# Nine experts in 14 blocks of 128 inner units in place of 18 of 96, with the router's shares spread from three bf16 parts

## The chip, the cores and the metric

The kernel runs on one core of one Trainium2 chip. The metric is the device time of one execution in microseconds, as the median of several runs. Times below are in us unless marked ns.

## The reference, cut to what matters

A small vision tower works on 32 images of 36 tokens, 192 channels wide (1152 tokens in all). Its first feed-forward layer is a mixture of experts: every token goes through a shared expert with weight 1 and through the best two of eight routed experts, weighted by their scores. An expert is two 192 x 192 products with a squared ReLU between them. The kernel computes all nine experts for all tokens; a share of zero drops an expert.

```python
shared = _mlp(x, w_fc_sh, w_proj_sh)     # _mlp: square(relu(x @ wfc)) @ wproj
scores = jax.nn.sigmoid(logits)          # logits = xf @ router_w.T
_, idx = jax.lax.top_k(scores + balance_bias, K)      # K = 2 of E = 8
tw = jnp.take_along_axis(scores, idx, axis=-1)
tw = tw / (tw.sum(-1, keepdims=True) + 1e-20)
combine = (jax.nn.one_hot(idx, E, dtype=tw.dtype) * tw[..., None]).sum(1)
h = jnp.square(jax.nn.relu(jnp.einsum('nc,ech->neh', xf, w1)))
y = jnp.einsum('neh,ehc->nec', h, w2)
routed = jnp.einsum('nec,ne->nc', y, combine)
return shared + routed.reshape(Bx, Tx, Cx)
```

## The kernel before

The whole tower is one program of nine stages, each made of blocks; at the end of a block all engines meet before the next one starts. Activations stand with channels on partitions: 192 channels are 2 chunks of 96 partitions (`KC`, `CP`), and tokens run along the free dimension in 3 chunks of 384 (`NCH`, `CH`). Data and matrix products are float32; the program writes each float32 matmul of this stage as one call, and the trace shows two TensorE instructions for each.

The stage `l0_ffn` has three blocks:

- `layer_norm` (lines 109 to 193). SyncE issues the loads of the stage at its start, in the order router weights, balance bias, w1, w2. VectorE normalizes three token chunks into `xn` (line 169); after them `beside` (line 886) copies 8 columns of the identity into `pick`, with which a matmul later spreads one expert's shares over 96 partitions.
- `route` (lines 778 to 871). TensorE makes the logits (line 894), ScalarE the sigmoid (811), VectorE picks the best two of eight in small steps that each wait for the one before (820 to 864), TensorE turns the shares from tokens on partitions to experts on partitions in 9 transposes (803), and VectorE copies them from PSUM (867) into `comb_t`.
- the experts (lines 902 to 980), for each token chunk `c` and expert `e`: `first` makes the expert's 192 hidden values, as two groups of 96 with two chunks of contraction each (4 matmuls, line 913), and a fifth matmul spreads its shares over 96 partitions (916; none for the shared expert). ScalarE applies the ReLU to both groups at once (950, 96 x 768). VectorE multiplies by the shares (969) and by the ReLU's output again (972), or squares only, for the shared expert (974). `second` adds the expert's output into two PSUM banks over all nine experts (4 matmuls, line 928). After a chunk VectorE adds the sum to `h` (977).

TensorE's order is `first(c, 0)`, then for each `e`: `first(c, e + 1)`, `second(c, e)`. So the path from the end of `first(e)` over ScalarE and VectorE to `second(e)` has `second(e - 1)` and `first(e + 1)` as cover. At the end of a chunk, `second(c, 8)` is followed by the next chunk's `first(c, 0)` and `first(c, 1)`.

Of the kernel before, what the change touches and what calls it, by code (L numbers as in the profile page):

```python
# [8 lines left out]
BF16 = mybir.dt.bfloat16  # L9
# [6 lines left out]
C = 192  # L16
# [62 lines left out]
def build(nc, a, out):  # L79
# [11 lines left out]
    with ctx:  # L91
# [686 lines left out]
        def route(name, group, top_n, logits, balance, comb_t):  # L778
# [7 lines left out]
            with ExitStack() as st:  # L786
# [6 lines left out]
                rtot = sb(st, name + "_rtot", [128, tiles])  # L793
                made, scored, stepped, combined, turned = (S("route_logits"), S("route_scored"), S("route_stepped"),
                                                           S("route_combined"), S("route_turned"))
                with nc.Block() as block:
                    @block.tensor
                    def _(pe):
                        pe.wait_ge(loaded(group).sem, loaded(group).total)
                        logits(pe, made)  # L800
                        pe.wait_ge(combined.sem, combined.at(1))
                        for i in range(tiles):
                            last = pe.transpose(ps[:8, 1 + i // 3, i % 3 * 128:(i % 3 + 1) * 128], comb[:, i, :],
                                                ident[:, :])
                        last.then_inc(turned.sem, 1)
# [13 lines left out]
                    def _(dve):  # L819
                        dve.memset(choice[:, :, :], 3 * NEG).then_inc(stepped.sem, 1)  # L820
# [36 lines left out]
                        else:  # L857
# [6 lines left out]
                        dve.tensor_tensor(comb[:, :, :], comb[:, :, :], bc(rtot[:, :].unsqueeze(2), [128, tiles, 8]),  # L864
                                          ALU.mult).then_inc(combined.sem, 1)
                        dve.wait_ge(turned.sem, turned.at(1))
                        dve.tensor_copy(comb_t[:, :].rearrange("p (b t) -> p b t", b=3), ps[:8, 1:4, :CH])
# [6 lines left out]
        def l0_ffn():  # L874
            with ExitStack() as st:
                w1 = sb(st, "moe_w1", [CP, E8 + 1, KC, C])
                w2 = sb(st, "moe_w2", [CP, E8 + 1, KC, C])
                wr = sb(st, "moe_router", [CP, KC, E8])
                bal = sb(st, "moe_balance", [128, E8])
                comb_t = sb(st, "moe_comb_t", [E8, T])  # L880
                pick = sb(st, "moe_pick", [E8, E8, CP])
                r = sb(st, "moe_r", [CP, 2, KC, CH])
                rc = sb(st, "moe_rc", [CP, KC, CH])
                hid = sb(st, "moe_hid", [CP, 2, KC, CH])
                def beside(dve):
                    dve.tensor_copy(pick[:, :, :], bc(ident[:E8, :E8].unsqueeze(2), [E8, E8, CP]))
                loads = (("router", ((wr[:, :, :], a["moe_router"]), (bal[:, :], a["moe_balance"]))),
                         ("moe", ((w1[:, :, :, :], a["moe_w1"]), (w2[:, :, :, :], a["moe_w2"]))),)
                layer_norm(h, xn, "ln1", loads=loads, also_dve=beside)
# [7 lines left out]
                route("r0", "router", 2, logits, bal[:, :], comb_t)  # L897

                NE = E8 + 1
                hidden, relued, shared_out, weighted, summed, added = (  # L900
                    S("moe_hidden"), S("moe_relued"), S("moe_rc_made"), S("moe_weighted"), S("moe_summed"), S("moe_added"))
                with nc.Block() as block:
                    @block.tensor
                    def _(pe):
                        pe.wait_ge(loaded("moe").sem, loaded("moe").total)

                        def first(c, e):
                            n = c * NE + e
                            if after_first(n - 1 if e else n):
                                pe.wait_ge(weighted.sem, weighted.at(n - 1 if e else n))  # L910
                            for m in range(KC):
                                for k in range(KC):
                                    last = pe.matmul(ps[:CP, 2 * (e % 2) + m, :CH], w1[:, e, k, m * CP:(m + 1) * CP],
                                                     xn[:, k, bass.ds(c * CH, CH)], start=k == 0, stop=k == KC - 1)
                            if e < E8:
                                last = pe.matmul(ps[:CP, 6 + e % 2, :CH], pick[:, e, :], comb_t[:, bass.ds(c * CH, CH)],
                                                 start=True, stop=True)
                            last.then_inc(hidden.sem, 1)

                        def second(c, e):  # L920
                            n = c * NE + e
                            pe.wait_ge(weighted.sem, weighted.at(n + 1))
                            if e == 0:
                                if after_first(c):
                                    pe.wait_ge(added.sem, added.at(c))
                            for m in range(KC):
                                for k in range(KC):
                                    last = pe.matmul(ps[:CP, 4 + m, :CH], w2[:, e, k, m * CP:(m + 1) * CP],
                                                     hid[:, e % 2, k, :], start=e == 0 and k == 0,
                                                     stop=e == NE - 1 and k == KC - 1)  # L930
                            last.then_inc(summed.sem, 1)

                        def chunk(c):
                            first(c, 0)
                            for e in range(NE):
# [1183 lines left out]
```

## Time and profile before

| what | us |
|---|---|
| median of 3 runs (4489.12 to 4490.82) | 4489.63 |
| the profiled execution, its own time | 4495.26 |
| its span, first to last instruction | 4493.5 |
| TensorE busy in the span | 4078.9 (91%) |
| VectorE busy | 3499.5 (78%) |
| the stage's normalization block | 349.0 to 365.4 |
| its routing block | 365.4 to 381.7 |
| its experts' block | 381.7 to 547.8 |

The stage takes about 199 us of the span. The layers behind it, a 16-layer recurrence above all (from about 1255 us on), take most of the rest. In the views, PE is TensorE's matmuls, PEld its weight loads, DVE is VectorE, ACT ScalarE, POOL GpSimd. A row of grouped instructions has line, engine, operation, output and inputs, shape, count, then busy us and mean ns, then the idle time of the engine before them. For matmuls a shape such as 96\*128 is contraction rows by output columns, and 96x384 the moving operand. A timeline row begins with start and length; a run of one engine's equal instructions is merged into one row with its count. A row of a stretch gives its length, busy us (and instructions) of PE, PEld, DVE, ACT, POOL, the granted TensorE clock as a share of 2.4 GHz, the DMA engines' share and GB/s.

### The profile page before, as it was taken

What the parts mean: (1) busy time and instruction counts of PE and PEld (TensorE: products, weight loads), DVE (VectorE), ACT (ScalarE), POOL (GpSimd) and SP (SyncE); (2) the same over time, 40 slices, a digit from 0 to 9 for tenths busy, and PEclk for the clock granted to TensorE, in tenths of its full rate; (3) what the DMA queues carried; (4) which work ended last, traced back from release to release, by engine and by line L of the source; (5) the groups of instructions that cost most, each with busy time, mean ns of one, the idle gap of its engine ahead of it and who ended that gap; (6) DMA issues with size and microseconds to landing.
All of it is one profiled execution on the core that took longest, in us unless ns stands there. A gap on an engine that the chain in (4) does not pass through costs nothing. (4 is left out here: it accounts for less than half of the span.)

```text
span 4493.5 us, 46256 instructions
## 1 busy us (share of the span) xinstructions
PE 4078.9 (91%) x15540; PEld 2541.0 (57%) x15540; DVE 3499.5 (78%) x3524; ACT 2771.2 (62%) x5175; POOL 2936.4 (65%) x1494
## 2 busy tenths in 40 slices
PE   6879999989869999999999999999999999999978
PEld 3665485778645555555555555555555555555533
DVE  2563342433159999999999999999999999999971
ACT  1341132123247877878877878878778788787741
POOL 1000000000039999999999999999999999999960
PEclk8878978766869999999999999999999999999996
DMA  2001000000022232322322323223223233232210
GB/s 64 1 1 24 8 1 26 1 19 1 1 98 90 104 121 91 125 100 91 135 91 100 125 91 116 110 90 134 91 93 130 92 109 117 90 128 98 85 50 8
DMA packets 51719, 342.64 MB, mean 76 GB/s; under 512 B 19911, under 2 KB 29808, under 8 KB 34908
## 3 DMA queue, kind: packets, MB, share of 16 engines
q1 hardware_dynamic: 51484, 339.69, 20.6%
q8 instruction: 126, 2.06, 0.2%
q14 instruction: 109, 0.89, 0.1%
HBM read 336.42 MB, written 3.24 MB: 76 GB/s over the span
## 5 line engine op out<-in xcount | busy, mean ns | idle before, releaser
L1701 POOL TENSOR_TENSOR m_hid<-m_hid,m_bcs 128x864 f32<-128x864 f32 x1024 | 2039.2, 2016 | 140.5 <-DVE m_hid L1693 74.0
L1693 DVE TENSOR_TENSOR_SCAN m_hid<-ps,m_hid 128x864 f32<-128x864 f32 x1024 | 1950.2, 1941 | 14.8 <-ACT ps L1612 6.2
L1612 ACT ACTIVATE ps<-m_dt,m_a_neg 128x280 f32<-128x280 f32 x3072 | 1339.9, 484 | 493.6 <-DVE m_hid L1693 490.2
L1723 PE MATMUL ps<-m_hid,ident 128*128 128x512 f32 (+1 forms) x4096 | 1591.0, 528 | 7.7 <-POOL m_hid L1701 7.7
L1723 PEld LDWEIGHTS ps<-m_hid,ident 128*128 128x128 f32 x4096 | 771.3, 190 | 684.3 <-issue 515.6
L1679 POOL TENSOR_TENSOR m_hid<-m_dtu,m_bcs 128x864 f32<-128x864 f32 x448 | 896.0, 2018 | 288.2 <-DVE m_dtu L1544 288.2
L277 POOL MEMSET at_v<- 108x2244 f32 x3 | 5.9, 1967 | 825.9 <-POOLq L121 825.9
L1618 PE MATMUL ps<-m_proj,ident 80*128 80x288 f32 x1152 | 373.9, 424 | 99.1 <-DVE m_hid L1659 34.1
L1670 DVE TENSOR_TENSOR m_hid<-m_dtu,ps 128x864 f32<-128x864 f32 x384 | 386.4, 1034 | 4.9 <-PE ps L1618 4.9
L1618 PEld LDWEIGHTS ps<-m_proj,ident 80*128 80x128 f32 x1152 | 199.4, 190 | 270.7 <-issue 220.9
L1463 DVE SCALAR_TENSOR_TENSOR m_cv<-ps,m_w_conv,m_cv 128x280 f32<-128x280 f32 (+2 forms) x576 | 251.5, 492 | 21.3 <-ACT m_cv L1449 16.7
L1612 ACT ACT_TABLE_LOAD x174 | 223.2, 1283 | 49.5 <-DVE m_hid L1693 47.2
L1749 PE MATMUL ps<-m_dt,m_w_now 128*96 128x288 f32 x768 | 199.8, 410 | 42.8 <-ACT m_proj L1510 40.3
L1420 PE MATMUL ps<-m_hn,m_w_gate 96*128 96x288 f32 (+2 forms) x1024 | 219.5, 368 | 16.1 <-DVE m_hid L1670 16.0
L1420 PE MATMUL ps<-m_hn,m_w_in 96*128 96x288 f32 (+2 forms) x1024 | 221.6, 371 | 11.2 <-DVE m_hn L1411 3.4
L1420 PEld LDWEIGHTS ps<-m_hn,m_w_gate 96*128 96x128 f32 x1024 | 171.2, 192 | 71.0 <-issue 49.9
L1420 PEld LDWEIGHTS ps<-m_hn,m_w_in 96*128 96x128 f32 x1024 | 174.4, 195 | 62.2 <-issue 37.1
L1659 DVE TENSOR_TENSOR m_hid<-m_dtu,ps 128x864 f32<-128x864 f32 x192 | 195.0, 1043 | 5.6 <-PE ps L1618 3.5
L1749 PEld LDWEIGHTS ps<-m_dt,m_w_now 128*96 128x96 f32 x768 | 120.0, 163 | 127.8 <-issue 75.2
L1521 PE MATMUL ps<-m_proj,m_w_dt 48*128 48x288 f32 (+2 forms) x512 | 117.5, 370 | 43.6 <-DVE m_hn L1411 42.9
L354 PEld LDWEIGHTS ps<-at_v,at_pt 108*108 108x108 f32 x1056 | 154.9, 245 | 0.0
L354 PE MATMUL ps<-at_v,at_pt 108*108 108x17 f32 (+1 forms) x1056 | 153.4, 302 | 0.0
(258 smaller groups left out, 4456.7 us busy)
## 6 DMA issues: line engine op xcount, KB each, us to landing
m_bcs<-bc_rows SPq DMA_DIRECT2D x128, 2304.0 KB, 11.9
m_w_next<-in_m_w_scan SPq DMA_DIRECT2D x16, 313.5 KB, 9.1
m_w_in<-in_m_w_in SPq DMA_DIRECT2D x16, 288.0 KB, 3.4
m_w_gate<-in_m_w_in SPq DMA_DIRECT2D x16, 288.0 KB, 14.5
patches<-in_patches SPq DMA_DIRECT2D x6, 576.0 KB, 6.6
moe_w<-in_moe_w SPq DMA_DIRECT2D x2, 1296.0 KB, 11.0
f_w<-in_f_w SPq DMA_DIRECT2D x4, 576.0 KB, 4.8
bc_rows<-m_proj SPq DMA_DIRECT2D x64, 36.0 KB, 1.5
```

What stands on the lines that cost most here:

```text
L354: last = pe.matmul(ps[:TW, 6 + half, col:col + VW], pt[:, e // 3, e % 3, :], v_all[:, t, head, :], start=True, stop=True)
L1420: last = pe.matmul(o, w[:, k, j * 128:(j + 1) * 128], hn[:, A % 2, k, t], start=first and k == 0, stop=k == KC - 1, skip_group_check=True)
L1463: last = dve.scalar_tensor_tensor(o, images(wide(WB)[:, j * Q4:(j + 1) * Q4])[:, :, :N - s], w_conv[:, j, 3 - s:4 - s], o, ALU.mult, ALU.add)
L1612: last = act.activation(d[:, :, 1:], images(dt[:, Q % 2, j, :])[:, :, 1:], ACT.Exp, scale=a_neg[:, j, n:n + 1])
L1618: pe.matmul(ps[:, WB + ROW_BANK[n], :Q4], bc(ident[:PR, row:row + 1], [PR, 128]), proj[:, Q % 2, :], start=True, stop=True).then_inc(shown ...
L1659: dve.tensor_tensor(hid[:, n, :, :], dtu[:, Q % 2, :, :], row_of(Q, n), ALU.mult).then_inc(early_driven.sem, 1)
L1670: dve.tensor_tensor(hid[:, n, :, :], dtu[:, Q % 2, :, :], row_of(Q, n), ALU.mult).then_inc(late_driven.sem, 1)
L1679: pool.tensor_tensor(hid[:, n, :, :], dtu[:, Q % 2, :, :], bc(bcs[:, Q % 2, n:n + 1, :], [128, JC, Q4]), ALU.mult).then_inc(driven_pool.se ...
L1693: dve.tensor_tensor_scan(v, wide(DECAY + 2 * (n % 2)), v, 0.0, ALU.mult, ALU.add).then_inc(scanned.sem, 1)
L1701: pool.tensor_tensor(hid[:, n, :, :], hid[:, n, :, :], bc(bcs[:, Q % 2, ST + n:ST + n + 1, :], [128, JC, Q4]), ALU.mult).then_inc(read_out ...
L1723: last = pe.matmul(wide(YB)[:, lo:hi], ident[:, :], v[:, lo:hi], start=False, stop=n == ST - 1, skip_group_check=True)
L1749: last = pe.matmul(ps[:CP, WB + m, :Q4], w_now[:, j, m * CP:(m + 1) * CP], yz(Q)[:, j, :], start=j == 0, stop=j == JC - 1)
```

## The change

The hidden units of the nine experts, 9 x 192 = 1728, are laid side by side and padded with 64 zero units to 1792 = 14 blocks of 128. A block may hold units of two experts. Per token chunk there are 14 turns in place of 9, and the turns run on over the chunks' ends: the next chunk's first block is made before the last block's `second`.

- `first`: 2 matmuls of 96 x 128 (contraction by columns), and one bf16 matmul that spreads the shares: `pick` (96 x 128, ones at the places of the block's experts) times `stacked` (96 x 384).
- `stacked` holds each share three times: as a bf16 part, the bf16 of what is left, and what is left then, in rows 0, 32 and 64, with a row of ones for the shared expert. The three add up to the float32 share. `route` makes the parts in six VectorE operations after the last multiply, transposes 96 columns a time in place of 8, and copies 96 rows, as bf16.
- `second`: 2 matmuls of 128 x 96. ReLU and the two multiplies work on 128 x 384; the shared expert has no form of its own any more.
- A new table `moe_pick` (96 x 1792, float32, 672 KB) is loaded between the balance bias and w1, within the group that the router waits for; GpSimd converts it to bf16 in the normalization block. VectorE's copy at line 886 is gone. w1 and w2 grow from 1296 KB each to 1344 KB.

```diff
 def route(...):            # stacked=None added to its arguments
+                    parts = sb(st, name + "_parts", [128, tiles, CP])
+                    rest = sb(st, name + "_rest", [128, tiles, 8])
+                    short = sb(st, name + "_short", [128, 2, tiles, 8], BF16)
...
+                                last = pe.transpose(ps[:CP, block_of, col:col + 128], parts[:, i, :], ident[:, :])
...
+                            dve.memset(parts[:, :, :], 0.0).then_inc(stepped.sem, 1)
+                            dve.wait_ge(stepped.sem, stepped.next())
+                            dve.memset(parts[:, :, 8:9], 1.0)
                         dve.memset(choice[:, :, :], 3 * NEG).then_inc(stepped.sem, 1)
...
+                            last.then_inc(stepped.sem, 1)
+                            dve.wait_ge(stepped.sem, stepped.next())
+                            dve.tensor_copy(short[:, 0, :, :], comb[:, :, :]).then_inc(stepped.sem, 1)
+                            dve.wait_ge(stepped.sem, stepped.next())
+                            dve.tensor_copy(parts[:, :, 0:8], short[:, 0, :, :])
+                            dve.tensor_tensor(rest[:, :, :], comb[:, :, :], short[:, 0, :, :],
+                                              ALU.subtract).then_inc(stepped.sem, 1)
+                            dve.wait_ge(stepped.sem, stepped.next())
+                            dve.tensor_copy(short[:, 1, :, :], rest[:, :, :]).then_inc(stepped.sem, 1)
+                            dve.wait_ge(stepped.sem, stepped.next())
+                            dve.tensor_copy(parts[:, :, 32:40], short[:, 1, :, :])
+                            dve.tensor_tensor(parts[:, :, 64:72], rest[:, :, :], short[:, 1, :, :],
+                                              ALU.subtract).then_inc(combined.sem, 1)
+                            dve.wait_ge(turned.sem, turned.at(1))
+                            dve.tensor_copy(stacked[:, :].rearrange("p (b t) -> p b t", b=3), ps[:CP, 1:4, :CH])
...
 def l0_ffn():
+            BLOCKS = -(-(E8 + 1) * C // 128)
...
-                def beside(dve):
-                    dve.tensor_copy(pick[:, :, :], bc(ident[:E8, :E8].unsqueeze(2), [E8, E8, CP]))
+                def beside(pool):
+                    pool.wait_ge(loaded("router").sem, loaded("router").total)
+                    pool.tensor_copy(pick[:, :, :], pick_f[:, :, :])
+                loads = (("router", ((wr[:, :, :], a["moe_router"]), (bal[:, :], a["moe_balance"]),
+                                     (pick_f[:, :, :], a["moe_pick"]))),
+                         ("moe", ((w1[:, :, :], a["moe_w1"]), (w2[:, :, :], a["moe_w2"]))),)
...
+                        def first(c, j):
+                            n = c * BLOCKS + j
+                            cols = slice(c * CH, (c + 1) * CH)
+                            if n >= 2:
+                                pe.wait_ge(shares_used.sem, shares_used.at(n - 1))
+                            for k in range(KC):
+                                pe.matmul(ps[:, n % 4, :CH], w1[:, k, j * 128:(j + 1) * 128], xn[:, k, cols],
+                                          start=k == 0, stop=k == KC - 1)
+                            pe.matmul(ps[:, 6 + n % 2, :CH], pick[:, j, :], stacked[:, cols],
+                                      start=True, stop=True).then_inc(hidden.sem, 1)
+
+                        def second(c, j):
+                            pe.wait_ge(weighted.sem, weighted.at(c * BLOCKS + j + 1))
+                            if j == 0 and c:
+                                pe.wait_ge(added.sem, added.at(c))
                             for m in range(KC):
+                                last = pe.matmul(ps[:CP, 4 + m, :CH], w2[:, j, m * CP:(m + 1) * CP], hid[:, j % 2, :],
+                                                 start=j == 0, stop=j == BLOCKS - 1)
                             last.then_inc(summed.sem, 1)
+                        blocks = [(c, j) for c in range(NCH) for j in range(BLOCKS)]
+                        first(*blocks[0])
+                        for n, (c, j) in enumerate(blocks):
+                            if n + 1 < len(blocks):
+                                first(*blocks[n + 1])
+                            second(c, j)
...
+                            act.activation(r[:, n % 2, :], ps[:, n % 4, :CH], ACT.Relu).then_inc(relued.sem, 1)
...
+                            dve.tensor_tensor(rc[:, :], r[:, n % 2, :], ps[:, 6 + n % 2, :CH],
+                                              ALU.mult).then_inc(shares_used.sem, 1)
+                            dve.wait_ge(shares_used.sem, shares_used.at(n + 1))
...
+                            dve.tensor_tensor(hid[:, n % BLOCKS % 2, :], rc[:, :], r[:, n % 2, :],
+                                              ALU.mult).then_inc(weighted.sem, 1)
+                            if n % BLOCKS == BLOCKS - 1:
+                                c = n // BLOCKS
+                                dve.wait_ge(summed.sem, summed.at(n + 1))
+                                hc = h[:, :, c * CH:(c + 1) * CH]
+                                dve.tensor_tensor(hc, hc, ps[:CP, 4:6, :CH], ALU.add).then_inc(added.sem, 1)
```

## Rows read from the trace of the kernel before

**Rows 1.** Stretches of the experts' block: length, busy by engine, clock, DMA.
```profile
381.70:385.60 3.90, 3.84 (x6) 1.81 (x7) 0.00 (x0) 0.00 (x0) 0.00 (x0) 0.50 0.02 4
385.60:546.60 161.00, 161.00 (x475) 73.06 (x473) 50.47 (x53) 21.77 (x27) 0.00 (x0) 1.00 0.00 0
```

**Rows 2.** Grouped instructions of the experts' block, two matmul lines.
```profile
L913 PE MATMUL ps<-xn,moe_w 96*96 96x384 f32 x216 | 76.3, 497 | 1.7 <-PEq L796 1.7
...
L916 PE MATMUL ps<-moe_comb_t,moe_pick 8*96 8x384 f32 x48 | 21.1, 520 | 0.0
```

**Rows 3.** Who waited for whom in the experts' block: us, times, longest.
```profile
ACT moe_r L950 <- PE ps L916: 133.4, 24, 13.6
```

**Rows 4.** Timeline of one expert's turn, three engines.
```profile
390.76 2.82 PE L928 MATMUL ps<-moe_hid,moe_w 96*96 96x384 f32 x8
...
396.09 0.88 PE L916 MATMUL ps<-moe_comb_t,moe_pick 8*96 8x384 f32 x2
396.90 2.82 PE L928 MATMUL ps<-moe_hid,moe_w 96*96 96x384 f32 x8
...
397.00 0.81 ACT L950 ACTIVATE moe_r<-ps 96x768 f32<-96x768 f32 x1 [5.34 <-PE ps L916]
...
397.84 0.95 DVE L969 TENSOR_TENSOR moe_rc<-moe_r,ps 96x768 f32<-96x768 f32 x1 [4.20 <-ACT moe_r L950]
...
398.83 0.95 DVE L972 TENSOR_TENSOR moe_hid<-moe_rc,moe_r 96x768 f32<-96x768 f32 x1
```

**Rows 5.** Timeline of TensorE in a later two-product layer.
```profile
728.71 1.13 PE L1020 MATMUL ps<-f_hs,f_w 128*96 128x384 f32 x3
729.68 7.91 PE L1009 MATMUL ps<-xn,f_w 96*128 96x384 f32 x24
```

**Rows 6.** Timeline of TensorE in an attention layer, bf16 before float32.
```profile
637.54 0.76 PE L333 MATMUL ps<-masks,ident_bf 108*108 108x324 bf16 x4
638.13 0.51 PE L362 MATMUL ps<-ident,at_o 108*96 108x108 f32 x2
```

**Rows 7.** Grouped instructions of other stages, nearest to the new shapes.
```profile
L1277 DVE TENSOR_TENSOR f_hid<-f_g,ps 128x384 f32<-128x384 f32 x12 | 6.7, 555 | 39.7 <-ACT f_g L1264 39.7
...
L396 ACT ACTIVATE at_v<-ps 108x384 f32<-108x384 f32 x11 | 5.4, 490 | 23.0 <-PE ps L305 23.0
...
L152 PEld LDWEIGHTS ps<-ident,ln_rstd 128*96 128x96 f32 x18 | 3.8, 280 | 0.7 <-DVE ln_rstd L165 0.7
```

**Rows 8.** Timeline of TensorE and VectorE at the end of the experts' block.
```profile
541.43 5.32 PE L928 MATMUL ps<-moe_hid,moe_w 96*96 96x384 f32 x16
...
546.79 0.95 DVE L977 TENSOR_TENSOR h<-h,ps 96x768 f32<-96x768 f32 x1 [3.37 <-PE ps L928]
```

**Rows 9.** Timeline of normalization's end and routing's end.
```profile
363.90 0.95 DVE L169 TENSOR_TENSOR xn<-ln_d,ps 96x768 f32<-96x768 f32 x1 [0.33 <-PE ps L152]
364.77 0.54 DVE L886 COPY moe_pick<-ident 8x768 f32<-8x768 f32 x1
...
377.70 0.23 DVE L864 TENSOR_TENSOR r_comb<-r_comb,r_rtot 128x72 f32<-128x72 f32 x1
...
377.99 2.08 PE L803 MATMUL ps<-ident,r_comb 128*8 128x128 f32 x9 [4.55 <-DVE r_comb L864]
380.11 1.35 DVE L867 COPY moe_comb_t<-ps 8x1152 f32<-8x1152 f32 x1 [2.18 <-PE ps L803]
```

**Rows 10.** The page's costliest GpSimd group, from the recurrence.
```profile
L1701 POOL TENSOR_TENSOR m_hid<-m_hid,m_bcs 128x864 f32<-128x864 f32 x1024 | 2039.2, 2016 | 140.5 <-DVE m_hid L1693 74.0
```

**Rows 11.** DMA issues of w1 and w2: count, KB each, us from issue to landing.
```profile
moe_w<-in_moe_w SPq DMA_DIRECT2D x2, 1296.0 KB, 11.0
...
DMA to landing us min/median/max: 8.7/11.0/13.2
```

**Rows 12.** Stretches of that later layer and of an attention layer.
```profile
722.00:760.00 38.00, 36.66 (x113) 19.44 (x114) 2.27 (x4) 6.96 (x12) 0.00 (x0) 1.00 0.00 0
...
600.00:620.00 20.00, 20.00 (x141) 18.92 (x140) 8.08 (x9) 6.44 (x10) 0.00 (x0) 0.50 0.00 1
```

More of the change, by code:

```diff
@@ L775, in _, with route @@
                     sp.wait_ge(stored.sem, 16)
-        def route(name, group, top_n, logits, balance, comb_t):
+        def route(name, group, top_n, logits, balance, comb_t, stacked=None):
             tiles = T // 128
@@ L896, in logits @@
                     last.then_inc(made.sem, 1)
-                route("r0", "router", 2, logits, bal[:, :], comb_t)
-                NE = E8 + 1
-                hidden, relued, shared_out, weighted, summed, added = (
+                route("r0", "router", 2, logits, bal[:, :], None, stacked)
+                hidden, relued, shares_used, weighted, summed, added = (
                     S("moe_hidden"), S("moe_relued"), S("moe_rc_made"), S("moe_weighted"), S("moe_summed"), S("moe_added"))
@@ L905, in _ @@
                         pe.wait_ge(loaded("moe").sem, loaded("moe").total)
[L907 to L910, printed above, removed]
-                            for m in range(KC):
[L912 to L930, printed above, removed]
-                            last.then_inc(summed.sem, 1)
@@ L933, in chunk @@
-                        def chunk(c):
-                            first(c, 0)
-                            for e in range(NE):
-                                if e + 1 < NE:
-                                    first(c, e + 1)
-                                second(c, e)
-                        chunk(0)
-                        for c in range(1, NCH):
-                            chunk(c)
+                        def first(c, j):
[8 more added lines that the diff above has]
+                                      start=True, stop=True).then_inc(hidden.sem, 1)
@@ L952, in _ @@
-                        chunk(0)
-                        for c in range(1, NCH):
-                            chunk(c)
+                        for n in range(NCH * BLOCKS):
+                            act.wait_ge(hidden.sem, hidden.at(n + 1))
+                            if n >= 2:
+                                act.wait_ge(weighted.sem, weighted.at(n - 1))
+                            act.activation(r[:, n % 2, :], ps[:, n % 4, :CH], ACT.Relu).then_inc(relued.sem, 1)
                     @block.vector
@@ L984, in l0_ffn @@
+                for s in (hidden, relued, shares_used, weighted, summed):
+                    s.raised(BLOCKS * NCH)
                 added.raised(NCH)
@@ L2009, in attention_masks, with moe_pick @@
     return np.ascontiguousarray(np.tile(m, (1, 1, 3)))
+def moe_pick():
+    t = np.zeros((CP, (E8 + 1) * C + 64), np.float32)
+    for e in range(E8):
+        for part in range(3):
+            t[32 * part + e, e * C:(e + 1) * C] = 1.0
+    t[E8, E8 * C:(E8 + 1) * C] = 1.0
+    return t.reshape(CP, -1, 128)
 def rope_tables():
```

80 lines of the change are left out of this document (31 added, 49 removed).

## The prediction, made before the changed kernel ran

> **What bounds the stage now.** I read first the stretches of the stage. In the experts' block TensorE is busy all the time: 161.00 of 161.00 us behind a cold start, where VectorE has 50.47 and ScalarE 21.77 [rows 1]. A busy PE alone proves little, so I went on to the waits: the longest chain of waits in the block is ScalarE's for TensorE's last matmul of `first`, 133.4 us over 24 turns [rows 3]. The other engines wait for TensorE, and not the other way round. The timeline of one turn confirms it: one `second` starts at 390.76 and the next at 396.90, so a turn with a routed expert takes 6.14 us, and ReLU and the two multiplies end at 398.83 + 0.95 = 399.78 [rows 4], while the `second` that needs them starts at 396.90 + 6.14 = 403.04: 3.3 us spare. What the block costs is what TensorE is given to do.
>
> **The unit.** A float32 matmul is two instructions: 108 calls of `first` show as 216 [rows 2]. Twenty-four instructions with 384 moving columns run 7.91 us, the last of them 0.49, so they start (7.91 - 0.49) / 23 = 0.3226 us apart, with 96 rows and 128 columns of weights; the last three of 128 x 96 before them start at 728.71, and 728.71 + 3 x 0.3226 = 729.68 is just where the others begin: same pace, and nothing lost between the two forms [rows 5]. So a float32 matmul costs 0.645 us, whether it fills 96 or 128 rows and columns of the array, and fewer, fuller matmuls are pure gain. A turn of 6.14 us is 16 x 0.3226 = 5.16 for eight matmuls and 0.98 for the spreading one. Two of its passes would be 0.645; the other 0.335 is at its two edges, about 0.17 at each, where the next weights aren't loaded under the running pass. What sets it apart is that it contracts 8 rows where its neighbours contract 96 [rows 2, 4]. The Trainium skill has a rule for it: "TensorEngine Tiling (Array Packing)", Tiling Modes, Key Properties, says that a change of tiling mode drains the array. The trace agrees in this place, and by the rule 24 x 0.335 = 8.0 us of the block are drains that end with the change, as `stacked` has 96 rows like its neighbours.
>
> **The experts' block, term by term.** Before: 24 x 6.14 + 3 x 5.16 = 162.8, plus the cold start. From 381.70 to 385.60 the clock is at 0.50 (1.2 GHz) [rows 1], which loses half of the 3.84 busy us, 1.9: together 164.7.
>
> - Passes: 42 turns x 4 matmuls x 2 x 0.3226 = 108.4.
> - Spreading in bf16: one instruction a matmul, as four of them with 324 columns show as four. They last 0.76 together, and the float32 one behind them starts 0.59 after the first, so one takes at most 0.59 / 4 = 0.147 and the switch to float32 costs nothing that shows [rows 6]. Scaled to 384 columns: 0.175 at most; half a float32 matmul's instruction, 0.161, at least. I take 0.17, so 7.1. The switch from float32 to bf16 at equal rows stands in no row; it is bounded by nothing, as in the other direction, and by the 0.335 of both edges, 14.1. I take nothing, the nearest row being that with equal contraction rows.
> - Cold start: 1.9 as before; the routing block in front is the same quiet one.
> - The chain behind `first` is hidden: ReLU starts 0.10 after the following pass begins [rows 4], takes 0.49, then 0.03, a multiply of 0.555 [rows 7], 0.04 [rows 4], another 0.555: 1.77, and 0.06 to TensorE (as from 377.93 to 377.99 [rows 9]). The cover is a whole turn, 8 x 0.3226 + 0.17 = 2.75 from one `second` to the next. Spare: 0.9 where 3.3 was. Removed cover would cost 1.8 a turn.
> - Chunk ends, new: VectorE must now add the chunk's sum to `h` before it weights the next chunk's first block, and TensorE's next-but-one group is that block's `second`. From the last `second`'s start: 4 x 0.3226 = 1.29 to the next pass; 0.20 until VectorE starts (0.16 to the end of the pass, 541.43 + 5.32 = 546.75, and 0.04) and 0.95 [rows 8], then 0.03 + 0.555 + 0.04 + 0.555, 0.06 to TensorE and 0.16 for a weight load that is no longer hidden: 3.84, where a turn gives 2.75. Stall 1.1, twice: 2.2. Behind VectorE's wait stand the two multiplies of the next block, for which `second` waits; ScalarE runs ahead. Bounds: nothing, if the add came in time, and the 2.2.
> - The end: the last `second` has only one `second` (1.29) as cover for 1.83 + 0.16: 0.7. Before, the last two ran as 16 instructions without a gap [rows 8].
>
> Sum: 108.4 + 7.1 + 1.9 + 2.2 + 0.7 = 120.3. Against 164.7 that is -44.4.
>
> **Normalization and routing.** VectorE's copy at line 886 ends the block at 365.31, the work before it at 364.85 [rows 9]: -0.46. GpSimd's conversion takes its place only if it ends later. The table's DMA is issued within the first us of the block, so at about 350, ahead of w1 and w2. These two landed 8.7 and 13.2 after their issue [rows 11]: 4.5 for 1296 KB in a running stream, and 4.2 before. So 672 KB lands at about 350 + 4.2 + 2.3 = 356.5 if the queue serves in order, and at 350 + 4.2 + 11.7 = 365.9 if only when all 3360 KB have. GpSimd takes 2016 ns for 864 elements of two inputs, 2.33 ns each [rows 10], so for 1792 of one input at most 4.2: done by 360.7, which VectorE's work hides, or by 370.1, and then the block ends 5.2 later. I take the first. w1 and w2 are there at about 366, and wanted at 381.7.
>
> After the last multiply of the router six operations follow in four dependent steps. A step of this size is 0.23 [rows 9] and 0.04 to the next on the engine [rows 4]; the two that wait for nothing add between nothing and as much, I take half: 4 x 0.27 + 2 x 0.13 = 1.3, from 1.1 to 1.6. The two memsets of `parts` stand ahead of VectorE's wait for the sigmoid, with TensorE's 36 logit instructions and ScalarE as cover: nothing; without it 864 x 1.35 / 1152 = 1.0. The transposes' pace is (2.08 - 0.42) / 8 = 0.21 [rows 9], set by 128 moving columns at 1.2 GHz; 96 columns of weights in place of 8 change it only if the load doesn't hide: from nothing to 9 x 0.28 = 2.5 [rows 7]. I take 0.2, for the first load. The copy stays at 1152 elements a partition, 1.35. Together -0.46 + 1.3 + 0.2 = +1.0.
>
> **The sum.** -44.4 + 1.0 = -43.4. The profiled execution took 4495.26 (a span of 4493.5 and 1.8 around it) and would take 4451.9. It is 5.6 above the median of the runs, so the median goes to 4489.63 - 43.4 = 4446.2. Later stages keep their work; how the clock's steps fall in them varies from run to run already, within the runs' spread of 1.7.
>
> **Rivals.** (a) The table is late: GpSimd ends at 370.1, and routing starts 5.2 later than I say: 4451.4. For it: it shares SyncE's queue with 2.6 MB; against: w1 landed 4.5 before w2, as in a queue that serves in order [rows 11]. 8 in 100.
> (b) The bf16 spreading drains the array: +14.1, so 4460. For it: 0.17 at each edge of the old one; against: [rows 6]. 7 in 100.
> (c) Slower than before: the clock. Stalls at chunk ends and a shorter cover leave TensorE at 1.2 GHz in the block. Then a turn takes 5.5, the block 42 x 5.5 + 0.7 = 231.7 in place of 164.7, and the whole 4489.63 + 67 + 1 = 4558. It decides from 87 us of the block at 1.2 GHz on, since half of such time is lost. For it: an attention layer is granted 0.50 over 20.00 us in which PE is busy throughout; against: the later layer keeps 1.00 over 38 us with the same passes and 1.34 us of waits between them [rows 12]. 3 in 100. The Trainium skill speaks for this rival in "TensorE: Matmul & The Clock Gate", A second HAM failure mode: psum-queue depth-cycling, where short idles between groups, with banks used in turn, make the clock swing; the later layer, which also takes its banks in turn, shows none of it.
> (d) The chain of ScalarE and VectorE isn't hidden: a turn takes as long as the chain. At 1.8 it can't matter; from 2.75 on it sets the turn, and from 3.8 on (164.7 less 4.8 of ends and cold start, over 42) nothing is won. With a turn of 3.0, say, 42 x 0.25 = 10.5 are lost: 4456.7. 2 in 100.
>
> **Chances.** My forecast 80, (a) 8, (b) 7, (c) 3, (d) 2. The bounds alone give 4443 (no stalls at chunk ends, cheaper steps) to 4449 (transposes that don't hide); with (a) and the runs' spread 4441 to 4455 leaves out (b), (c) and the outer part of mine. A measurement of this kernel can tell 0.2%, 9 us, from no change: faster by more 0.95, within 0.01, slower by more 0.04.
>
> **What would show it.** Right: 336 float32 and 42 bf16 instructions in the experts' block, a `second` every 2.75 us, PE idle twice by about 1.1 and once by 0.7, the block some 120 us long with the clock at 1.00 behind its first 4 us; VectorE's new steps over 1.3 us; GpSimd's copy done before VectorE's last normalizing multiply. Wrong: gaps at the bf16 pass's edges, a turn longer than 2.8, the clock at 0.50 inside the block, or routing that starts behind GpSimd.

## The result, and the profile after

The changed kernel took 4443.66 us, median of four runs (4440.25 to 4444.94), beside 4490.23 for the kernel before (four runs, 4489.12 to 4497.97): ratio 0.9887, interval 0.9871 to 0.9903 (the two medians alone would give 0.9896). The median falls inside the range I gave, but the ratio, put on the time before that I started from, does not: 0.9887 x 4489.63 = 4438.9, 7.3 below the forecast of 4446.2 and 2.1 below the low end of the range. The whole interval of the ratio, 4431.7 to 4446.1 on that time, lies just below the forecast. The profiled execution took 4444.94, a span of 4443.2.

**By stage, not by total.** I cut the traces where the normalizations begin: everything ahead of the changed stage, the changed stage, the three stages behind it (an attention layer, the two-product layer of [rows 12], the next attention layer), and the rest. First a second trace of the kernel before (taken later, `before_again` below), then the kernel after; of each the changed stage and the three behind it (a table of all parts stands below). Columns: stretch, its length, busy time (and instructions) of PE, PEld, DVE, ACT, POOL, granted clock, DMA share, GB/s.

```profile
344.36:539.63 195.27, 185.37 (x591) 91.83 (x592) 63.02 (x99) 27.39 (x34) 0.00 (x0) 0.95 0.06 14
539.63:950.29 410.66, 387.63 (x2169) 295.77 (x2169) 151.94 (x207) 103.44 (x160) 4.03 (x3) 0.75 0.04 10
```
```profile
344.11:496.17 152.06, 139.55 (x490) 81.93 (x490) 62.41 (x139) 26.25 (x49) 1.67 (x1) 0.92 0.09 23
496.17:901.74 405.57, 382.95 (x2169) 293.84 (x2169) 152.02 (x207) 103.54 (x160) 4.03 (x3) 0.76 0.04 10
```

The changed stage gives 195.27 - 152.06 = 43.2; I had forecast 43.4. The three stages behind it have the same instructions in both kernels, engine by engine, and yet they are 410.66 - 405.57 = 5.1 us shorter. The rows show where: PE's busy time falls by 387.63 - 382.95 = 4.7, while DVE and ACT stay within 0.1. The same matmuls ran more of their time at the higher clock (0.76 in place of 0.75 on the mean). Added up from the traces' records of the granted clock, the three stages spent 201.4 us at 0.50 before and 191.2 after; what is lost at 0.50 is half of that time, and half of the 10.2 us between them is the 5.1. That is the gain I had left out.

**The experts' block.** Two stretches, to be held against [rows 1]:

```profile
373.87:379.76 5.89, 5.89 (x10) 3.06 (x11) 1.11 (x2) 0.49 (x1) 0.00 (x0) 0.50 0.00 0
379.76:494.80 115.04, 113.28 (x369) 61.22 (x367) 47.32 (x84) 20.16 (x41) 0.00 (x0) 1.00 0.00 1
```

The cold start (the stretch at 0.50 with which the block begins) lasts 5.89 us where it lasted 3.90, and the rest stays at 1.00. Its grouped matmul lines, which answer to [rows 2], show two instructions for a float32 matmul and one for bf16, 336 and 42 as forecast:

```profile
L945 PE MATMUL ps<-xn,moe_w 96*128 96x384 f32 x168 | 63.9, 503 | 1.7 <-PEq L800 1.7
L955 PE MATMUL ps<-moe_hid,moe_w 128*96 128x384 f32 x168 | 61.4, 487 | 1.8 <-DVE moe_hid L985 1.8
L947 PE MATMUL ps<-moe_stacked,moe_pick 96*128 96x384 bf16 x42 | 14.1, 335 | 0.0
```

The waits (us in total, times, longest): ScalarE still waits for TensorE, as in [rows 3], and TensorE for VectorE three times only.

```profile
ACT moe_r L972 <- PE ps L947: 107.0, 42, 12.7
...
PE ps L955 <- DVE moe_hid L985: 1.8, 3, 0.6
```

One turn, beside [rows 4]: from one `second` at 382.51 to the next at 385.26 is 2.75. The bf16 pass begins at 385.10 and the float32 one behind it 0.16 later, the pace of a pass; no gap at either edge.

```profile
382.51 1.46 PE L955 MATMUL ps<-moe_hid,moe_w 128*96 128x384 f32 x4
...
383.81 1.46 PE L945 MATMUL ps<-xn,moe_w 96*128 96x384 f32 x4
383.83 0.56 DVE L985 TENSOR_TENSOR moe_hid<-moe_rc,moe_r 128x384 f32<-128x384 f32 x1
...
385.10 0.33 PE L947 MATMUL ps<-moe_stacked,moe_pick 96*128 96x384 bf16 x1
...
385.26 0.49 PE L955 MATMUL ps<-moe_hid,moe_w 128*96 128x384 f32 x1
```

A chunk's end: the add to `h` stands ahead of the next block's multiplies, and `second` starts 419.03 - (418.06 + 0.16) = 0.81 later than it could.

```profile
416.96 0.95 DVE L991 TENSOR_TENSOR h<-h,ps 96x768 f32<-96x768 f32 x1 [2.37 <-PE ps L955]
...
418.06 0.33 PE L947 MATMUL ps<-moe_stacked,moe_pick 96*128 96x384 bf16 x1
...
419.03 0.56 PE L955 MATMUL ps<-moe_hid,moe_w 128*96 128x384 f32 x1 [0.65 <-DVE moe_hid L985]
```

**Normalization and routing**, beside [rows 9]: GpSimd's copy and VectorE's last normalizing multiplies; then routing's last operations.

```profile
350.88 1.67 POOL L918 CAST moe_pick<-moe_pick_f 96x1792 bf16<-96x1792 f32 x1 [314.88 <-DMA moe_pick_f<-in_moe_pick]
355.62 1.81 DVE L169 TENSOR_TENSOR xn<-ln_d,ps 96x768 f32<-96x768 f32 x2 [0.33 <-PE ps L152]
...
368.46 0.23 DVE L875 TENSOR_TENSOR r_comb<-r_comb,r_rtot 128x72 f32<-128x72 f32 x1
...
369.74 0.22 DVE L893 TENSOR_TENSOR r_parts<-r_rest,r_short 128x72 f32<-128x72 f32 x1
370.02 2.16 PE L811 MATMUL ps<-ident,r_parts 128*96 128x128 f32 x9 [5.82 <-DVE r_parts L893]
```

The copy is done at 350.88 + 1.67 = 352.55, five us ahead of the multiplies' end at 355.62 + 1.81 = 357.43. Its table had landed 5.9 us after the issue, w1 and w2 12.5 at the median (11.0 in [rows 11]): the transfers landed in the order of their issue.

### The profile page after: what moved, and what is told of

The parts are those of the page before. It is cut to its first block and busy times, and to the rows that moved or that the text cites. A ratio compares the mean times of both kernels' runs of the same rounds, so it can differ in the third digit from the quotient of the medians.

```text
span 4443.2 us, 46204 instructions
## 1 busy us (share of the span) xinstructions
PE 4026.6 (91%) x15438; PEld 2525.4 (57%) x15438; DVE 3498.9 (79%) x3564; ACT 2776.0 (62%) x5190; POOL 2939.1 (66%) x1495
## 5 line engine op out<-in xcount | busy, mean ns | idle before, releaser
L1430 PE MATMUL ps<-m_hn,m_w_in 96*128 96x288 f32 (+2 forms) x1024 | 221.4, 371 | 10.3 <-DVE m_hn L1421 3.4
## 6 DMA issues: line engine op xcount, KB each, us to landing
moe_w<-in_moe_w SPq DMA_DIRECT2D x2, 1344.0 KB, 12.5
```

The source lines that it names most:

```text
L1430: last = pe.matmul(o, w[:, k, j * 128:(j + 1) * 128], hn[:, A % 2, k, t], start=first and k == 0, stop=k == KC - 1, skip_group_check=True)
```

## The experiments

Two questions. In the block: did the spreading pass get cheap because it contracts 96 rows like its neighbours, or because it is bf16? Behind the block: did the later stages gain because the clock's steps depend on when work arrives, or because the change left them something lighter? Beside the times, the stages in each trace, in us (the block from its first `first` to the next normalization; the last column is how much of the three stages behind was run at a granted clock of 0.50, added up from the trace's records of the clock):

```
                   ahead  stage  (norm. routing  block)  three behind  rest      at 0.50
before             349.2  198.9  (16.46 16.14 166.30)    410.7         3534.8   201.4
before_again       344.4  195.3  (14.22 14.75 166.30)    410.7         3545.3   201.4
after              344.1  152.1  (13.65 16.11 122.30)    405.6         3541.5   191.2
after_again        344.1  152.1  (13.66 16.08 122.32)    405.6         3541.8   191.1
delay1             343.6  152.9  (13.65 16.08 123.19)    401.3         3534.7   180.9
delay2             343.3  153.9  (13.65 16.11 124.16)    407.1         3538.2   194.6
before_delay1      342.6  204.3  (14.09 15.36 174.82)    410.8         3538.6   201.4
before_delay2      343.4  197.0  (14.13 14.55 168.36)    406.1         3530.8   190.9
blocks_alone       343.0  188.2  (13.65 14.75 159.78)    417.2         3542.1   218.5
spread_alone       344.2  178.3  (13.78 15.70 148.82)    403.8         3541.9   187.7
spread_f32_96rows  345.1  171.5  (13.78 15.70 142.03)    407.1         3538.2   194.6
spread_bf16_9rows  343.8  164.4  (13.78 15.70 134.89)    411.3         3541.1   204.8
chain_plus2        344.6  166.9  (13.66 16.06 137.20)    404.4         3538.2   187.7
two_sums           342.8  150.3  (13.65 16.10 120.53)    410.3         3538.9   201.4
warm5              343.6  148.7  (13.66 15.12 119.93)    405.5         3534.8   191.2
warm5_two          344.9  147.1  (13.78 15.14 118.15)    404.3         3534.8   187.7
```

**after_again and before_again**, both kernels unchanged.

> The changed kernel once more. Theory L (the gain is the experts' block alone; what else differed between the two first traces is TensorE's clock, which falls differently in every execution): the experts' block again 121.5 to 124 us long, the stages in front of it and behind it off by several us either way against the first trace of it, the start of the normalization block anywhere from 343 to 350 us, that block itself 13.6 to 16.2; ratio to before 0.989 to 0.991. Theory S (the change also speeds the stages whose code it does not touch): normalization again below 14 us, the stages behind the experts again some 3 us shorter in sum than before, ratio 0.988 or less.

> The kernel before, one look. Theory L: experts' block 166.3 us within 1.5, but the start of the normalization block 343 to 350 us and that block 14.1 to 16.5, so that other stages differ from the first trace of the same program by up to 5 us each. Theory S: all untouched stages within 1 us of the first trace of before.

After again: 4441.46, ratio 0.9884 (0.9869 to 0.9899); before again, one run: 4497.37. Neither theory came out whole: the block repeats within 0.02 us and the three stages behind it within 0.1, in either kernel, although the kernel before reached them 8.4 us apart. What differs between the two traces of the kernel before lies ahead (349.2 and 344.4), in normalization and routing (together 32.6 and 29.0), and in the rest (3534.8 and 3545.3). So in these four traces the 5.1 us go with the version and not with the run. Whether they do in each of the timed runs, which vary more than that, isn't shown.

**spread_f32_96rows**: float32 shares and table, still 96 rows.

```diff
-                stacked = sb(st, "moe_stacked", [CP, T], BF16)
+                stacked = sb(st, "moe_stacked", [CP, T])
-                pick = sb(st, "moe_pick", [CP, BLOCKS, 128], BF16)
+                pick = pick_f
-                def beside(pool): ...   # the copy to bf16
```

> The changed kernel with the shares spread in float32, still from 96 rows, without GpSimd's conversion. If what the old spreading lost at its edges hung on its 8 contraction rows (theory R): no loss here, a turn of 2.58 + 0.645 = 3.23 us in place of 2.75, the experts' block 20.3 us longer than in the changed kernel, the whole near 4464. If it hung on a float32 spreading matmul between the products as such (theory F): a turn of 3.56, 34 us longer, near 4478.

**spread_bf16_9rows**: bf16, but only the first part and the row of ones.

```diff
-                            pe.matmul(ps[:, 6 + n % 2, :CH], pick[:, j, :], stacked[:, cols],
+                            pe.matmul(ps[:, 6 + n % 2, :CH], pick[:9, j, :], stacked[:9, cols],
```

> The changed kernel with the bf16 spreading matmul cut to the first 9 of its 96 rows, so that only the first part of each share (and the shared expert's 1) is used and the shares are rounded to bf16. Theory R (the loss hangs on few contraction rows): a turn of 2.75 + 0.335 = 3.08 us, the experts' block 14 us longer than in the changed kernel, the whole near 4458. Theory F (it hangs on float32): a turn of 2.75, nothing lost, near 4444.

4463.71 (0.9934, 0.9919 to 0.9949) and 4461.26 (0.9925, 0.9904 to 0.9946). TensorE's timeline, float32 on 96 rows, then bf16 on 9:

```profile
391.58 1.46 PE L952 MATMUL ps<-moe_hid,moe_w 128*96 128x384 f32 x4
...
394.17 0.81 PE L944 MATMUL ps<-moe_stacked,moe_pick_f 96*128 96x384 f32 x2
394.81 0.49 PE L952 MATMUL ps<-moe_hid,moe_w 128*96 128x384 f32 x1
```
```profile
393.69 1.53 PE L955 MATMUL ps<-moe_hid,moe_w 128*96 128x384 f32 x4
...
396.44 0.33 PE L947 MATMUL ps<-moe_stacked,moe_pick 9*128 9x384 bf16 x1
396.70 0.56 PE L955 MATMUL ps<-moe_hid,moe_w 128*96 128x384 f32 x1
```

Float32 on 96 rows: a turn of 394.81 - 391.58 = 3.23, ten passes of 0.3226, no gap. Bf16 on 9 rows: a turn of 396.70 - 393.69 = 3.01, 0.26 above 2.75; over the block it is (134.89 - 122.30) / 42 = 0.30 a turn. Part of the 12.59 is a longer cold start, 10.16 us in place of 5.89; half of the 4.27 more is lost, and without it the block gives 0.25 a turn.

So few rows make the edges, in either data type; bf16 makes the pass shorter, and with 9 rows its edges cost 0.26 where float32's cost 0.36 (next experiment).

**blocks_alone**: 14 blocks, spreading in float32 on 9 rows, routing as before. **spread_alone**: the new spreading and routing in the kernel before, 18 groups.

```diff
-                stacked = sb(st, "moe_stacked", [CP, T], BF16)
+                stacked = sb(st, "moe_stacked", [E8 + 1, T])
...
-                route("r0", "router", 2, logits, bal[:, :], None, stacked)
+                route("r0", "router", 2, logits, bal[:, :], stacked[:E8, :])
...
```
```diff
-                pick = sb(st, "moe_pick", [E8, E8, CP])
+                pick = sb(st, "moe_pick", [CP, E8, CP], BF16)
...
```

> Only the 14 blocks of 128; the shares are spread as before, in float32 from few rows (9, the ninth being the shared expert's 1), by 42 matmuls in place of 24, and routing makes no bf16 parts. By my terms a turn is 2.58 + 0.98 = 3.56 us, so the experts' block is 42 x 0.82 = 34 us longer than the changed kernel's 122.3: 156.5, only 10 less than before; the whole near 4477. If the gain came from fuller matmuls, as a rival reading says, it would stay below 4460.

> Only the spreading in bf16 from 96 rows, with its work in routing; the experts stay in 18 blocks of 96. By my terms 24 turns lose 0.82 us each: the experts' block 166.3 - 19.6 = 146.7, routing 1.35 longer, normalization 0.5 shorter, the whole near 4471, give or take 5 for the stages that nobody touched. Rival: the bf16 matmul also lengthens its neighbours, and the block stays above 150.

4489.69 (ten runs, 4469.99 to 4504.91; ratio 1.0, 0.9986 to 1.0014) and 4469.18 (0.9947, 0.9931 to 0.9964). In the block they save 6.5 and 17.5, both together 44.0. Some of that gap is the cold start, which lasted 14.09 us in blocks_alone and 6.75 in spread_alone, where it lasted 3.9 before and 5.89 after; half of it is lost. Without it they save 11.6 and 18.9, both together 45.0. The other 14.5 are close to 18 x (0.98 - 0.16) = 14.8: blocks_alone has 42 spreading matmuls of the old, dear form where the kernel before has 24. The cold start of blocks_alone, and one of its turns:

```profile
371.40:385.49 14.09, 14.09 (x20) 5.63 (x20) 2.22 (x4) 0.98 (x2) 0.00 (x0) 0.50 0.01 1
```

```profile
397.18 1.53 PE L953 MATMUL ps<-moe_hid,moe_w 128*96 128x384 f32 x4
...
399.94 0.91 PE L945 MATMUL ps<-moe_stacked,moe_pick 9*128 9x384 f32 x2
400.77 0.56 PE L953 MATMUL ps<-moe_hid,moe_w 128*96 128x384 f32 x1
```

It takes 400.77 - 397.18 = 3.59, and 3.59 - 3.23 = 0.36 is the price of both edges. The 6.5 that its block saves are given back at once behind it, where the three stages take 417.2 in place of 410.7, with 218.5 us at 0.50 in place of 201.4. Against the changed kernel these stages cost 11.6 us more and the cold start 4.1, which covers the 12.7 by which the total missed the 4477 expected. The total alone would have said that fewer, fuller blocks are worth nothing.

**delay1, delay2, before_delay1, before_delay2**: one or two idle VectorE operations of 0.96 us behind the last add, in the kernel after and before; all else untouched.

```diff
+                        for i in range(1):          # 2 in the other
+                            if i:
+                                dve.wait_ge(more.sem, more.at(i))
+                            dve.tensor_tensor(r[:, :, :], r[:, :, :], r[:, :, :], ALU.max).then_inc(more.sem, 1)
```

> The changed kernel with one idle-making VectorE operation (0.96 us, on data that nobody reads any more) behind the experts' last addition, so that every later stage starts about 1 us later. The three stages behind the experts (attention, feed-forward, attention) took 147.4, 69.0 and 194.2 us in both traces of before, and 150.1, 66.0 and 189.5 in both traces of the changed kernel, with the same code: 410.6 against 405.6. Theory P (they hang on where TensorE's clock steps fall, which is set by the moment at which they start): their lengths change by 1 to 6 us, in no proportion to the delay. Theory Q (the changed code itself, say by what it leaves in memory or in the instruction stream, sets them): 150.1, 66.0, 189.5 again within 0.5.

> As the one before, with two such operations (1.95 us). Theory P: again other lengths than with one or with none, the sum anywhere from 404 to 412 us. Theory Q: 150.1, 66.0, 189.5 within 0.5.

> The kernel before, with one idle-making VectorE operation of 0.95 us behind the experts' last addition. With the changed kernel such delays moved the three stages behind it from 405.6 us to 401.3 and 407.1. If the 410.6 of before is such a draw too, it moves by 1 to 6 us here, with nothing of the change in the kernel. If it belongs to the old code (theory Q), it stays 410.6 within 0.5.

> As the one before, with two such operations (1.9 us): again another sum of the three stages if it is a draw, between 400 and 418; 410.6 within 0.5 if it belongs to the old code.

One run each: 4434.32, 4444.26, 4497.95, 4479.17. The three stages behind, in delay1 (after has 382.95 us of PE in the same 2169 instructions):

```profile
496.49:897.79 401.30, 378.68 (x2169) 289.57 (x2169) 152.02 (x207) 103.28 (x160) 4.03 (x3) 0.77 0.04 10
```

About 1 us of added idling shortens the three stages by 4.3, 2 us lengthen them by 1.5, and in the kernel before 2 us shorten them by 4.6. All of it is PE's busy time at equal work (378.68, 384.48 and 383.17 us), and the last column of the table follows it: 10.3 us less at 0.50, 3.4 more, 10.5 less, somewhat over twice the change in length each time.

An added operation delays the stages, and it is also a change of the program. Two pairs of traces tell these apart. warm5 (below) has ten matmul instructions that after doesn't have, and its run was on another chip than after_again's, but its three stages begin with the clock's steps at the same places, and they take the same time (405.5 and 405.6; stage by stage 150.0, 66.0, 189.5 and 150.1, 66.0, 189.5). chain_plus2 and warm5_two, whose programs differ from each other in the block and in routing, agree in the same way (404.4 and 404.3, both 187.7 us at 0.50). The first stretches of the three stages, up to the clock's first fall and behind it, in after, warm5, delay1 and before_again:

```profile
496.17:502.65 6.48, 6.48 (x36) 4.59 (x36) 2.85 (x3) 3.05 (x4) 0.00 (x0) 1.00 0.53 139
502.65:509.48 6.83, 6.22 (x30) 6.14 (x30) 1.71 (x3) 1.04 (x2) 0.00 (x0) 0.50 0.00 0
```
```profile
492.30:498.74 6.44, 6.44 (x36) 4.55 (x36) 2.85 (x3) 3.01 (x4) 0.00 (x0) 1.00 0.53 140
498.74:505.57 6.83, 6.22 (x30) 6.13 (x31) 1.64 (x3) 1.07 (x2) 0.00 (x0) 0.50 0.00 0
```
```profile
496.49:505.54 9.05, 8.44 (x52) 6.47 (x53) 3.07 (x4) 4.08 (x5) 0.00 (x0) 1.00 0.39 100
505.54:508.95 3.41, 3.32 (x17) 2.97 (x15) 1.96 (x3) 0.00 (x0) 0.00 (x0) 0.50 0.00 0
```
```profile
539.63:547.84 8.21, 7.99 (x48) 6.02 (x48) 2.85 (x3) 3.99 (x5) 0.00 (x0) 1.00 0.42 111
547.84:551.25 3.41, 3.02 (x14) 3.02 (x15) 1.27 (x3) 0.09 (x1) 0.00 (x0) 0.50 0.00 0
```

So the change need not have left the later stages anything lighter: where the clock's steps fall behind the stages' beginning decides, and a shift of when work reaches them is enough to move those. The first fall alone doesn't foretell the rest: spread_alone has it after 8.1 us, like before_again, and still takes 403.8.

before_delay1 held the sum (410.8, each stage moved by up to 2.7), so by the sum alone its expectation failed. Its own block was 8.5 longer, ahead of the added operation:

```profile
372.01:391.63 19.62, 19.62 (x30) 7.60 (x31) 3.81 (x4) 1.61 (x2) 0.00 (x0) 0.50 0.00 1
```

TensorE ran all of 19.6 us at 1.2 GHz before the clock rose, where [rows 1] have 3.9. Half of the 15.7 more is 7.9, near the 7.6 by which the block is longer than 166.30 and the 0.96 added. The operation stands behind this stretch and can't have made it; what did, the traces don't show.

**chain_plus2**: two more VectorE operations of 0.56 between the two multiplies of each block.

```diff
+                            dve.tensor_tensor(rc2[:, 0, :], rc[:, :], rc[:, :], ALU.max).then_inc(more.sem, 1)
...
+                            dve.tensor_tensor(rc2[:, 1, :], rc2[:, 0, :], rc2[:, 0, :], ALU.max).then_inc(more.sem, 1)
```

> The changed kernel with two more dependent VectorE operations (128 x 384, 0.59 us each with the step, on values that they leave as they are) between the two multiplies of every turn: the chain behind `first` grows from 1.83 to 3.01 us. By the spare of 0.9 that I gave it, a turn becomes 3.01 in place of 2.75, the experts' block 11 us longer, 133. If `second` must be let go before its weights load, as the trace of the changed kernel suggests, the spare is 0.65 and an exposed load comes on top: 0.45 to 0.53 a turn, the block 141 to 145. If the cover were wider still: 122.

4455.89, one run. The block grows by 137.20 - 122.30 = 14.9, and neither the 11 nor the 19 to 23 written down was met. The regular turns alternate, 2.88 and 3.05 in the first chunk, 2.82 and 3.11 later: 2.97 on the mean, near the 3.01 that a spare of 0.9 gives, so the 0.22 more of about 38 such turns make some 8 us. Most of the rest lies at the two chunk ends. There TensorE now waits 1.83 us for VectorE, where after has 0.65, and behind each wait its clock falls back to 0.50:

```profile
424.70:428.11 3.41, 3.41 (x7) 1.48 (x6) 1.43 (x3) 0.00 (x0) 0.00 (x0) 0.50 0.02 5
469.07:472.49 3.42, 3.42 (x7) 1.79 (x6) 1.89 (x4) 0.00 (x0) 0.00 (x0) 0.50 0.02 5
```

So the mechanism of rival (c), a clock that falls at the chunk ends, is real in this variant and absent in the changed kernel.

**two_sums, warm5, warm5_two**: the chunk's sum in banks used in turn, so that the add comes behind the next chunk's first multiplies; five idle matmuls behind the logits, so that the clock is up when the block begins; both.

```diff
-                            if j == 0 and c:
-                                pe.wait_ge(added.sem, added.at(c))
+                            if j == 0 and c >= 2:
+                                pe.wait_ge(added.sem, added.at(c - 1))
...
```
```diff
+                            for _ in range(5):
+                                pe.matmul(ps[:CP, 5, :CH], ones_mean[:CP, :CP], xn[:, 0, :CH], start=True, stop=True)
```

> The changed kernel with two pairs of PSUM banks for the sums, used in turn by the chunks (`first` then uses two banks in place of four), and VectorE's addition to `h` moved behind the next chunk's first block. If the two gaps of 0.81 us at the chunks' ends come from that addition, they go, with their exposed weight loads: the experts' block 122.3 - 1.8 = 120.5. Rival: the addition then holds up the second block, and 122.3 stays. The whole: 4435 to 4450, by where the clock's steps then fall in the stages behind; that isn't the edit's doing.

> The changed kernel with 5 float32 matmuls (96 x 96 x 384, nobody reads their result) after the logits, while TensorE waits 5.8 us for VectorE's choice of experts. If a busy TensorE brings the clock up to 1.00 before the experts start: routing from 16.1 to about 15, the experts' block from 122.3 to 120.4 (its cold start of 1.9 gone). Rival: in the idle time between the transposes and the experts the clock falls again, and only routing gains; or the 5 outlast VectorE's steps, and routing gets longer.

> Both of the last two edits together: the experts' block 118.6 and routing 15 if both do what they should, 4 to 5 us off the stage of the changed kernel. The whole goes with it only by what the stages behind draw: 4432 to 4447.

two_sums: 4444.28, ratio 0.9894 (0.9877 to 0.991). Its block is 1.8 shorter, both stalls gone, as expected; the add to `h` now stands behind the next block's second multiply. The total shows nothing of it, as the three stages behind take 410.3. warm5, one run at 4434.37: the idle matmuls fit into the wait for the shares, the transposes behind them run in 1.15 in place of 2.16, and the block has no cold start:

```profile
363.51 6.18 PE L807 MATMUL ps<-xn,ones_mean 96*96 96x384 f32 x10
369.53 1.15 PE L814 MATMUL ps<-ident,r_parts 128*96 128x128 f32 x9
372.37 1.53 PE L948 MATMUL ps<-xn,moe_w 96*128 96x384 f32 x4 [1.69 <-PEq L800]
```

warm5_two: 4432.85, ratio 0.9876 (0.9857 to 0.9895), the stage 5.0 shorter than after. One of its five runs took 4450.45, and the intervals overlap: the stage is better in the trace, the total is not separated from after's.

## Why the prediction was wrong, and where it held

The step that failed is the last of the sum: "Later stages keep their work; how the clock's steps fall in them varies from run to run already, within the runs' spread of 1.7". They keep their work and not their time. I sized the term at 0 with 1.7 either way, from three runs of one kernel, though the same paragraph has an execution 5.6 above their median. Between the two kernels it measured -5.1 in three stages, the same in two traces of each, and over all versions those stages take 401.3 to 417.2. What the runs showed in its place is the clock: these stages take about 310 us plus half of the time that they run at 0.50 (308 to 311 in all sixteen traces), and that time was 10.2 us less after the change. The spread was too narrow as well: the kernel before took 4480.82 to 4501.29 over 34 timed runs. The medians lie 46.6 apart, 3.4 more than the stage against before_again gives; the 5.1 cover that, and what the varying stages ahead and at the end (and normalization and routing, which took 3.6 longer in the first trace of before) leave on a median, the traces don't split. Which way a given shift moves the clock's steps stays open: nothing here foretells the sign, so that the change gained by it and did not lose is luck.

The rest, step by step, against before_again:

- Experts' block -44.0, forecast -44.4. The turn is 2.75 as summed, so passes and bf16 spreading stand. Cold start: 5.89 us at half clock lose 2.9, forecast 1.9 because routing in front was the same; with that routing in front it lasted up to 19.6, so the reason didn't hold. Chunk ends: 0.81 each, forecast 1.1; this hides 0.6 of the 1.0 by which the cold start was missed. The end: 493.33 - (491.40 + 1.29) = 0.64, forecast 0.7.
- The edges of the old pass, 0.335 for 8 rows, come from the rows: 0.26 in bf16 and 0.36 in float32 for 9 rows, nothing for 96 in either. The Trainium skill's rule that a change of tiling mode drains the array ("TensorEngine Tiling (Array Packing)", Tiling Modes, Key Properties) agrees with all four; that the array changes its mode, no trace shows.
- Normalization 14.22 to 13.65, -0.57, forecast -0.46; GpSimd's copy took 1.67, bounded by 4.2.
- Routing 14.75 to 16.11, +1.36, forecast +1.5: VectorE's steps 369.96 - 368.69 = 1.27 for 1.3, transposes 2.16 beside 2.08. Routing itself varies with the clock (16.14 in the first trace of before), so this agreement is worth less than the others.
- The stage: -43.2, forecast -43.4.
- Rivals: the table was not late, bf16 drained nothing, the chain was hidden, and the clock stayed at 1.00 behind the cold start. chain_plus2 shows that rival (c) exists in a near variant: with waits of 1.83 us at the chunk ends in place of 0.65 the clock did fall there.

I had looked for the clock inside the block, as the slower rival, and not in the stages that the edit doesn't touch. In the traces the cold start differs between versions (3.9, 5.9, 10.2, 14.1, 19.6 us). The Trainium skill has the nearest rule: "TensorE: Matmul & The Clock Gate", What's actually happening, says that the cold stretch varies even between runs of one kernel and that the ramp is below 1% of a typical span. The two traces that each kernel has here don't show the first (3.8 and 3.8 us before, 5.9 and 5.9 after). The second holds in size, even for all steps of the three stages together: the 5.1 of 4490 us are 0.1%, and yet they outweigh all other errors of the sum.

## What to carry to other kernels

Forecast and judge a change by its own stage: here the stage came out 0.2 us from the sum, while untouched stages behind it moved by -9.4 to +6.5 us with versions and with 1 us of idling, enough to hide a gain of 6.5 whole (blocks_alone) or to add 5 that nobody made. Put such a draw into the range of any total where matmul stages run at a mean granted clock between 0.50 and 1.00. Look at the clock inside the changed stage too before a difference is put down to an edit: the cold start alone took 5.1 from the gain of blocks_alone. Give a short matmul among long ones as many contraction rows as its neighbours; where two edits act on the same turn, price them together, since 11.6 and 18.9 (cold starts apart) made 45.0.

## What the runs showed of the hardware

The clock's rise under a dense run of matmuls took 3.9, 5.9, 10.2, 14.1 and 19.6 us in the traces shown, all behind a routing block in which TensorE mostly waits. Behind waits of 1.83 us the clock fell to 0.50 within a dense block, behind waits of 0.65 it didn't. One or two operations of 0.96 us on VectorE ahead of a stage changed TensorE's busy time in the three stages behind by -4.3 and +1.5 us, and two traces of one kernel agreed there within 0.1. At equal rows TensorE goes from float32 to bf16 and back without a gap, and between 96 and 128 rows too; between 9 and 96 or 128 it loses 0.26 (bf16) to 0.36 us (float32) for the two edges. GpSimd's float32 to bf16 copy cost 1.67 us / 1792 = 0.93 ns an element, against 2.33 for its multiply in [rows 10].
